# Two-layer transformer block: the second QKV projection as three bf16 products of split operands

## The edit

The float32 weights are no longer loaded whole. A casting DMA on GpSimd's queue brings their high part, and three more chunks, ahead of the others, bring the float32 values from which GpSimd makes the low part between `mask_keys(2)` and the latent softmax of the first attention. The transposed rows are kept as a bf16 high part (ScalarE) and low part (VectorE, from PSUM). A projected tile is high x high, high x low and low x high, twelve bf16 products of the same shape summed in PSUM. The chunks' order is QKV, `down`, `gu`.

```diff
-DOWN_CHUNKS = 4
-CHUNKS = NE + DOWN_CHUNKS
+QKV_CHUNKS, DOWN_CHUNKS = 3, 4
+CHUNKS = QKV_CHUNKS + DOWN_CHUNKS + NE
...
-        wqkv_f = sb("wqkv_f", [P, 3 * H * HD1])
+        wqkv_b = sb("wqkv_b", [P, 2, 3 * H * HD1], BF16)
...
         def staged_chunk(k):
...
+            if k < QKV_CHUNKS:
+                q = slice(1024 * k, 1024 * k + 1024)
+                return "wqkv", ins["wqkv1"][:, q], wqkv_b[:, 0, q], wqkv_b[:, 1, q]
...
-            load(sp, "wqkv")
             load(sp, "late")
             for k in range(CHUNKS):
-                if k == 0:
-                    sp.wait_ge(b_copied, 1)
-                elif k == 1:
+                if k == 1:
                     sp.wait_ge(q0_ps, 2 * NG)
-                else:
+                if k > 1:
                     sp.wait_ge(split, k - 1)
-                sp.dma_start(slots[k % 2], staged_chunk(k)[0]).then_inc(slot_loaded[k % 2], 16)
+                sp.dma_start(slots[k % 2], staged_chunk(k)[1]).then_inc(slot_loaded[k % 2], 16)
...
-            pool.dma_start(gu_b[:, 0, :, :], ins["gu"]).then_inc(high_loaded[0], 16)
+            pool.dma_start(wqkv_b[:, 0, :], ins["wqkv1"]).then_inc(high_loaded["wqkv"], 16)
+            pool.dma_start(gu_b[:, 0, :, :], ins["gu"]).then_inc(high_loaded["gu"], 16)
             mask_keys(1)
             mask_keys(2)
+            for k in range(QKV_CHUNKS):
+                split_chunk(k)
             pool.wait_ge(lmx_ready, 1)
             pool.tensor_tensor(lpf, lpf, lat_bc(lmx), ALU.subtract).then_inc(ls_ready, 1)
...
-            chunk = 0
+            chunk = QKV_CHUNKS
...
-            copy_xnT(2, xnT)
+            copy_xnT(2, xh[:, 0, :])
...
-            pe.wait_ge(loaded["wqkv"], all_of["wqkv"])
+            pe.wait_ge(split, QKV_CHUNKS)
             pe.wait_ge(xnT_ready, 3)
...
-                for t in range(T):
-                    tile = slice(t * P, (t + 1) * P)
-                    last = mm(ps[:, tile_bank(p, kind), tile], xnT[:, tile], wqkv_f[:, q])
+                for kx, kw in ((0, 0), (0, 1), (1, 0)):
+                    if p == 0 and kind == 0 and kx:
+                        pe.wait_ge(xl_ready, 2)
+                    for t in range(T):
+                        tile = slice(t * P, (t + 1) * P)
+                        last = mm(ps[:, tile_bank(p, kind), tile], xh[:, kx, tile], wqkv_b[:, kw, q],
+                                  start=t == 0 and kx == 0 and kw == 0, stop=kx == 1)
                 last.then_inc(pj, 1)
...
             take_means(xn_ready, 3 * T)
+            low_xnT(2)
```

More of the change, by code:

```diff
@@ L224, in build @@
                  "rope": ("cs", "qkn"),
-                 "wqkv": ("wqkv1",),
                  "late": ("wo1", "gate_w", "tri")}
@@ L228, in build @@
         all_of = {g: 16 * len(names) for g, names in loads.items()}
-        staged = {"masks": masks_f, "cs": cs, "qkn": qkn, "wqkv1": wqkv_f}
+        staged = {"masks": masks_f, "cs": cs, "qkn": qkn}
         slots = (stage[:, 2, :], first_w[:, 0:1024])
         slot_loaded = [sem("slot%d_loaded" % k) for k in range(2)]
-        high_loaded = [sem("high_%s_loaded" % k) for k in ("gu", "down")]
+        high_loaded = {k: sem("high_%s_loaded" % k) for k in ("wqkv", "down", "gu")}
         names = """ones_set warm_set sel_set minus_set var_ready root_pool root_act masks_set abs_sums gam_ps thr_set quantized csq_set split
@@ L279, in staged_chunk @@
         def staged_chunk(k):
[L281 to L285, removed]
+            if k < QKV_CHUNKS:
+                q = slice(1024 * k, 1024 * k + 1024)
+                return "wqkv", ins["wqkv1"][:, q], wqkv_b[:, 0, q], wqkv_b[:, 1, q]
+            if k < QKV_CHUNKS + DOWN_CHUNKS:
+                q = slice(1024 * (k - QKV_CHUNKS), 1024 * (k - QKV_CHUNKS) + 1024)
+                return "down", ins["down"][:, q], down_b[:, 0, q], down_b[:, 1, q]
+            e = k - QKV_CHUNKS - DOWN_CHUNKS
+            return "gu", ins["gu"][:, e, :], gu_b[:, 0, e, :], gu_b[:, 1, e, :]
         def qk_bank(i):
@@ L342, in split_chunk @@
             def split_chunk(k):
-                _, hi, lo = staged_chunk(k)
+                kind, _, hi, lo = staged_chunk(k)
                 pool.wait_ge(slot_loaded[k % 2], 16 * (k // 2 + 1))
-                pool.wait_ge(high_loaded[k < DOWN_CHUNKS], 16)
-                if k == DOWN_CHUNKS:
+                pool.wait_ge(high_loaded[kind], 16)
+                if k == QKV_CHUNKS + DOWN_CHUNKS:
                     pool.wait_ge(b_tr, 2 * PAIRS)
@@ L412, in _ @@
             rope_tables()
-            pool.dma_start(down_b[:, 0, :], ins["down"]).then_inc(high_loaded[1], 16)
+            pool.dma_start(down_b[:, 0, :], ins["down"]).then_inc(high_loaded["down"], 16)
             pool.wait_ge(mix_ready, len(GATE_PARTS))
```

## The computation

```python
def _L1_attn_ref(x, wqkv, wo, q_norm_w, k_norm_w):
    qkv = jnp.einsum('btc,oc->bto', x, wqkv)          # 512 tokens x 128 -> 3 x 1024
    q, k, v = jnp.split(qkv, 3, axis=-1)
    q, k, v = (to_heads(q), to_heads(k), to_heads(v))
    q = _rope(_rmsnorm(q, q_norm_w), cos, sin)
    k = _rope(_rmsnorm(k, k_norm_w), cos, sin)
    attn = softmax(causal(einsum('bhtd,bhsd->bhts', q, k) * D ** -0.5))
    out = einsum('bhts,bhsd->bhtd', attn, v)
    return einsum('bte,ce->btc', out, wo)

x = x + _layernorm(_L0_attn_ref(_layernorm(x), ...))  # window of 128 and 64 latent tokens
x = x + _layernorm(_L0_ffn_ref(_layernorm(x), ...))   # ternary weights
x = x + _layernorm(_L1_attn_ref(_layernorm(x), ...))
x = x + _layernorm(_L1_ffn_ref(_layernorm(x), ...))   # 8 experts, the best 2
```

## Baseline

| what | us |
| --- | --- |
| device time, median of 3 runs | 311.21 (310.71 to 311.81) |
| profiled execution: first to last instruction, slowest core | 297.1 |
| the same, all 8 cores | 294.3 to 297.1 |
| busy: TensorE, VectorE, ScalarE, GpSimd | 260.9, 201.4, 172.9, 155.5 |
| 25 to 95 us: TensorE, VectorE, GpSimd busy of 70.0 | 62.39, 43.62, 22.97 |
| 125 to 165 us: TensorE, VectorE, GpSimd busy of 40.0 | 37.84, 39.67, 34.42 |

### One profiled run, no edit

How to read it: one execution, slowest core, us unless ns; L and a number is a source line. 1 busy time by engine, 2 the same in 40 slices (tenths; PEclk the granted TensorE clock), 3 DMA queues, 4 the chain that set the end, 5 groups by cost and what they waited for, 6 DMA issues and landing times.

```text
span 297.1 us, 7018 instructions; the slowest of 8 cores (294.3 to 297.1 us)
## 1 busy us (share of the span) xinstructions
PE 260.9 (88%) x2797; PEld 189.7 (64%) x2797; DVE 201.4 (68%) x476; ACT 172.9 (58%) x323; POOL 155.5 (52%) x144
## 2 busy tenths in 40 slices
PE   8699988999786858989999998998899899999970
PEld 3345656574343646667677666787548799999960
DVE  3666386438568568999999998457166855555545
ACT  1266955453240665998978975654118566666640
POOL 1425029940000399988887863656114465565551
PEclk9799999999999998999999999999999999999996
DMA  7999500034000210001211200562000000000001
GB/s 150 268 199 200 129 2 0 3 57 86 2 0 0 85 60 0 2 13 60 74 26 46 74 2 2 156 192 81 2 0 3 0 4 2 0 2 3 2 0 35
DMA packets 7040, 15.04 MB, mean 51 GB/s; under 512 B 1984, under 2 KB 4192, under 8 KB 6624
## 3 DMA queue, kind: packets, MB, share of 16 engines
q1 hardware_dynamic: 6288, 11.08, 12.9%
q0 software_dynamic: 288, 3.15, 6.5%
q10 hardware_dynamic: 432, 0.37, 0.5%
HBM read 17.48 MB, written 0.26 MB: 60 GB/s over the span
## 4 chain that ended last, share of the span: by engine, by line
PE 47%; DVE 28%; ACT 10%; issue 8%; POOL 4%; DMA 1%; POOLq 1%; DVEq 0%; ACTq 0%
PE ps L719 43%; DVE mxw L1490 5%; DVE region L1498 5%; DVE ve L1474 2%; DVE bst L1222 2%; ACT ps L649 1%; DVE gu_b L1466 1%; DMA x<-in_x 1%; POOL region L469 1%; ACT region L648 1%; DVE region L1478 1%; PE ps L730 1%; DVE region L1449 1%; DVE vmem L1482 1%; PE ps L1102 1%
## 5 line engine op out<-in xcount | busy, mean ns | idle before, releaser
L719 PE MATMUL ps<-masks_b,ident_b 128*128 128x128 bf16 (+2 forms) x295 | 54.6, 296 | 4.0 <-DVE mv L1225 2.6
L719 PE MATMUL ps<-region 128*128 128x256 bf16 (+7 forms) x428 | 53.1, 287 | 4.2 <-DVE mxw L1490 2.1
L469 POOL TENSOR_TENSOR region<-stage,region 128x512 bf16<-128x512 f32 x32 | 37.0, 1162 | 32.0 <-ACT region L704 31.8
L719 PE MATMUL ps<-xh,gu_b 128*128 128x256 bf16 x384 | 46.7, 273 | 0.0
L1591 DVE TENSOR_TENSOR stage<-region,ps 128x256 f32<-128x256 f32 x64 | 26.1, 419 | 24.8 <-ACT region L710 24.6
L719 PEld LDWEIGHTS ps<-masks_b,ident_b 128*128 128x128 bf16 x295 | 23.5, 99 | 27.9 <-issue 9.7
L719 PEld LDWEIGHTS ps<-xh,gu_b 128*128 128x128 bf16 x384 | 36.4, 98 | 3.7
L719 PEld LDWEIGHTS ps<-region 64*128 64x128 bf16 (+3 forms) x428 | 25.2, 97 | 20.3 <-DVE mxw L1490 4.2
L710 ACT ACTIVATE region<-ps 128x256 f32<-128x256 f32 x64 | 23.8, 385 | 18.0 <-PE ps L719 17.9
L719 PE MATMUL ps<-wqkv_f,norm 128*128 128x128 f32 x192 | 27.5, 290 | 2.2 <-DVE gu_b L1466 2.1
L1490 DVE TENSOR_REDUCE mxw<-ps 128x2 bf16<-128x1024 f32 (+3 forms) x32 | 25.6, 824 | 5.2 <-PE ps L719 5.1
(11 more groups left out here) (198 smaller groups left out, 457.3 us busy)
## 6 DMA issues: line engine op xcount, KB each, us to landing
gu_b<-in_gu POOLq DMA_DIRECT2D x1, 2048.0 KB, 23.0
stage<-in_gu SPq DMA_DIRECT2D x4, 512.0 KB, 4.0
first_w<-in_gu SPq DMA_DIRECT2D x4, 512.0 KB, 4.2
wqkv_f<-in_wqkv SPq DMA_DIRECT2D x1, 1536.0 KB, 22.5
down_b<-in_down POOLq DMA_DIRECT2D x1, 1024.0 KB, 10.1
stage<-in_down SPq DMA_DIRECT2D x2, 512.0 KB, 3.5
first_w<-in_down SPq DMA_DIRECT2D x2, 512.0 KB, 3.9
first_w<-in_w SPq DMA_DIRECT2D x2, 256.0 KB, 4.7
```

What stands on the lines that cost most here:

```text
L469: pool.tensor_tensor(h1[:, n % 4, 1, :], h1f[:, n % 4, :], h1[:, n % 4, 0, :], ALU.subtract)\
L719: return pe.matmul(o, l, r, start=start, stop=stop, skip_group_check=True)
```

## Expected

The prediction took VectorE to bound the second layer's attention, with TensorE setting the end only during the fill. About 0.9 us off, perhaps a few tenths more, less 0.1 us, subtractions free: likeliest 310.0 us, range 308.0 to 312.0.

## Measured

The kernel now needs 1.3% less time.

| | before | changed |
| --- | --- | --- |
| device time, median of 22 recorded runs, us | 311.31 (310.63 to 328.52) | 309.89 (304.88 to 327.54) |
| ratio, 95% interval | | 0.9866 [0.9822, 0.9911] |
| profiled execution: span of the slowest core, us | 297.1 | 308.5 |
| the same: device time, us | not recorded | 310.53 |

By the ratio the change makes the kernel 1.3% faster; by the two medians it is 0.5%. Executions of this program fall on two levels of time, with TensorE's granted clock lowered on some cores at the upper one, and the ratio sets eight executions of the changed kernel, three from the lower level (304.88 to 305.46 us) and five from the upper one (308.25 to 309.23 us), against executions of before at 310.6 to 312.9 us, none of which lies at its lower level.

The account below looks back on a forecast made before the run.

Parts of the forecast that it names:

- 0.9 us off: Second layer's projections, pipeline fill: three stretches holding a projected tile, each 0.31 us shorter, take about 0.9 us off the end.
- 0.1 us back: Second layer's first projected tile: its third product waits for the rows' new low part on VectorE, charged 0.1 us.
- a few tenths: Outside the three fill stretches: perhaps a few tenths of a us more come off where TensorE leads elsewhere.
- the 7.6 us that TensorE saves: Second layer's projections: 288 bf16 products take 19.9 us against 27.5 us for 96 float32 ones; most falls under VectorE.
- the 12.80 us in which GpSimd idles: GpSimd's wait for the latent maxima: three subtractions, 7 us together, cost nothing there if chunks and bf16 weights have landed.
- The sentence that the queue ahead was as long as before: Early DMA loads: the bytes moved grow by 1.5 MB, while the queue ahead of them stays as long as before.
- The named way to the other side: First attention: chunks land late, GpSimd reaches the latent softmax some 4 us late, ScalarE then TensorE wait; about 313 us.
- the chance of 0.20: Whole kernel: the chance given to the change making it slower by over 0.3%.

## Review

### Why the prediction came near in its number and was wrong in its reasons

The prediction was 310.0 us, 0.4% below 311.21, and the recorded median is 309.89 us. That they agree is luck: what makes up the number is something else than what was summed. The sum's named terms, 0.9 us off and 0.1 us back, give 310.4 us; the rest was "a few tenths".

**The main cause of the measured outcome is that the recorded executions lie on two levels of TensorE's clock, and that the change costs time at one and saves some at the other.** Of the 22 recorded executions of before, 21 took 310.6 to 312.9 us and one 328.5; of the changed kernel, three took 304.9 to 305.5 us and the other 19 took 308.2 us or more, with a median of 310.18. Its executions of 305 us show a mean granted clock of 0.96 to 0.98 on all cores, those of 308 us and more one below 0.90 on some; in the trace of one such execution six cores were granted about 0.81 from 15 to 175 us. Before is the same in this: run again on three chips, each of its 20 executions at 310.5 us or more has cores with a mean clock below 0.90, and none of its 17 at 298.8 to 300.4 us has one.

At the lower level, on a chip where 9 of 13 executions of before took 299 to 300 us, the changed kernel took 304.8 us, ratio 1.0182 [1.0125, 1.0238]: some 5.5 us slower. The bf16 products with both parts of the weights brought by DMA, without chunks and subtractions, took 299.63 us there, ratio 1.0005 [0.9990, 1.0021]. The staging with float32 products, on another chip, took 305.0 and 305.45 us. So at full clock the whole loss is staging.

At the upper level the comparison is by cores. Cores with a mean clock of 0.86 to 0.90 lasted 308.9 us on the mean in before, 305.7 with the products alone and 307.1 in the changed kernel; cores at 0.95 or more lasted 296.0, 295.9 and 301.1. A core with a lowered clock thus gains 3.2 us by the products and loses 1.4 us of it again by the staging. The kernel's time is that of its slowest core, and by the medians, 310.18 against 311.31 us, some 1.1 us or 0.4% is left. The recorded 1.3% is that gain together with three executions at 305 us that are set against none of before at 299.

Step by step:

- **VectorE bounds the second attention, and the 7.6 us that TensorE saves fall under it.** Right at full clock: TensorE's projections fell from 27.5 to 20.5 us with the products alone, and the time stayed at 299.63 against 299.36 us. But the step was read from a trace with a span of 297.1 us and then added to a time of 311 us. The error in method was to pass over these 14 us between the trace and the time: the trace was of another level of clock than the timed runs. In the changed kernel at 0.81, TensorE is as full as VectorE in the second attention, 38.05 us against 38.15 of the 40 us from 125 to 165, where at full clock it is 34.91 against 39.46. So at the lowered clock the step failed: its term of 0.9 us stood where the products gained 3.2 us of a core's span. That the 3.2 us come from the second attention is argued from these figures and not shown.
- **0.9 us come off while the pipeline of head pairs fills.** Wrong. A tile of twelve bf16 products did take 0.84 us, as estimated (0.83). The first tile gained nothing, since the low part of the rows, charged with 0.1 us, took its place in the chain: 2.98 us from the transposes to its end against 2.96 before. With the products alone the fill took 18.1 us as the mean of the cores, against 17.4 in before, so it grew by 0.7 us. This nearly cancels the 0.8 us won in the steady steps (77.3 against 78.1 us). The granted clock in the fill was 0.83 to 0.94 over the eight cores, against 0.94 to 1.00; that it is the cause of the longer fill is not shown.
- **The three subtractions fall into the 12.80 us in which GpSimd idles, and cost nothing.** Wrong, and the costliest step: the 5.5 us at full clock stand where the sum had 0. They took 2.13 us each, near the estimated 2.3, but the first chunk came 25 us after its issue (13.22 to 38.15 us), and the third was issued only after the first subtraction. The sentence that the queue ahead was as long as before looked at the wrong thing: in before the load at that place, the float32 weights, was first used at 99.21 us.
- **The named way to the other side: GpSimd reaches the latent softmax some 4 us late, which holds ScalarE and then TensorE up.** This is what happened. It was 5.66 us late (47.21 against 41.55 us), ScalarE waited 5.94 us for it and TensorE 4.79 us for ScalarE, which made TensorE's next work 4.44 us late. What the prediction had not counted came on top: after that wait TensorE ran 6.80 us at a granted 0.50 (1.2 GHz), while before kept 1.00 through the same stretch, and another 2.83 us were lost. The means after the feed-forward layer end at 101.06 us instead of 93.78, 7.3 us later, on core 0. It deserved more than the chance of 0.20.

Moving the subtractions behind the rope tables, where GpSimd has another idle 12 us, did not help: with the softmax on time the kernel took 306.2 us. VectorE instructions with both inputs in SBUF grew beside the subtractions, on core 0 from 0.69 to 3.62 and from 0.56 to 2.49 us, on the chain that ends the first attention; and on the slowest core TensorE was granted 0.51 from 72 to 89 us, where before had 1.00.

What stays open: what brings the lowered clock, and whether the change makes it rarer (by their times, 3 of 22 recorded executions escaped it, against none of before); where in an execution of before it lies; and why the staging costs 5.1 us of a core's span at full clock and only 1.4 us at the lowered one.

### What to carry to other kernels

Set the profiled execution's span beside the timed runs first: if they differ by more than the about 2 us seen in every execution here, as 297 and 311 did, the trace and the times are of different conditions, and a sum read from one cannot be added to the other. Then compare cores of the same granted clock, as a median or a ratio over both levels says little of either. An idle stretch of an in-order engine is free only if what the new work waits for has landed; put a load that another engine's chain will stand behind where its landing, not its issue, comes before the gap. And when work moves to GpSimd, look at which VectorE instructions with two SBUF inputs will run beside it, not only at whether GpSimd is idle.

### What the runs showed of the hardware that was not expected

- A granted clock of 0.81, neither 1.2 nor 2.4 GHz. In the changed kernel's trace cores 2 to 7 had it from about 15 to 175 us, broken by short stretches of 0.50, while cores 0 and 1 had 1.00 and 0.50 only. The Trainium skill, page "TensorE: Matmul & The Clock Gate", section "Seeing it yourself", has such a third state at 13/16 of the clock, put on a whole die by a limiter of current; this trace agrees on the ratio, and differs on the die: cores 2 and 3 fell and cores 0 and 1 of the same four did not. In all 45 executions on record that have cores with a mean clock below 0.90, of all the kernels, such cores come in whole pairs (0 and 1, 2 and 3, 4 and 5, 6 and 7).
- VectorE's two-input instructions of 0.69 and 0.56 us took 3.62 and 2.49 us beside GpSimd's subtractions of 2.13 us, while four additions with one input in PSUM, beside the first of these subtractions, kept their 0.88 us.
- A chunk of 512 KB that lands in about 4 us later in the kernel took 25 us when it was issued at 13.22 us, behind the kernel's first loads.
